# Router norm written once, token-major logits, and 16-bit 0/1 matrices in a decoder block with routed experts

## The diff under test

The norm is written straight into `xn` and TensorE transposes from there; `xn_now` and its copy are gone. The transposed tile becomes the stationary operand of one matmul for each tile with the gate matrix moving, so that the logits come out token-major; the row evacuation and the transposes back are gone. The loops over blocks are unrolled on all three engines. The 0/1 matrices of the choice and of the ranks, the tie-break weights and the matrices that multiply them become float16; ScalarE makes the float16 copies of the constants after the exponential. Ranks, places and probabilities stay float32. The core of the diff:

```diff
-        above = sb("above", [P, HI * P])
-        equal = sb("equal", [P, HI * P])
+        above = sb("above", [P, HI * P], F16)
+        equal = sb("equal", [P, HI * P], F16)
...
-        chosen = sb("chosen", [P, HI * P])
+        low = sb("low", [P, HI * P], F16)
+        tie = sb("tie", [P, HI * P], F16)
+        chosen = sb("chosen", [P, HI * P], F16)
...
-        hit = sb("hit", [P, TILES, E])
-        hit2 = sb("hit2", [P, TILES, E])
+        hit = sb("hit", [P, TILES, E], F16)
+        hit2 = sb("hit2", [P, TILES, E], F16)
+        best = sb("best", [P, TILES], F16)
...
-        onehot = sb("onehot", [P, TILES, E])
+        onehot = sb("onehot", [P, TILES, E], F16)
...
@@ ScalarE @@
-            def evacuate_row(b, par):
-                act.wait_ge(s_row, b + 1)
-                after(act, s_lg, b - 1)
-                act.activation(row[par][:, :], row_ps[par][0:E, :], ACT.Copy).then_inc(s_rowe, 1)
...
+            for b in range(BLOCKS):
+                evacuate(b, b % 2)
+                if b:
+                    take_logits(b - 1, (b - 1) % 2)
+            take_logits(BLOCKS - 1, (BLOCKS - 1) % 2)
             act.wait_ge(s_shift, 1)
             act.activation(logits[:, :, :], logits[:, :, :], ACT.Exp).then_inc(s_exp, 1)
+            act.activation(ident_half[:, :], ident, ACT.Copy).then_inc(s_cast, 1)
+            act.activation(lower_half[:, :], cst[:, C_LOWER:C_LOWER + P], ACT.Copy).then_inc(s_cast, 1)
+            act.activation(ones_half[:, :], cst[:, C_ONES:C_ONES + P], ACT.Copy).then_inc(s_cast, 1)
+            act.activation(rest_half[:, :, :].rearrange("p t e -> p (t e)"), cst[:, C_REST:C_RUN], ACT.Copy).then_inc(s_cast, 1)
...
@@ TensorE @@
-                    mm = pe.transpose(xT_ps[par][:, t, :], xn_now[par][:, t, :], ident)
+                    mm = pe.transpose(xT_ps[par][:, t, :], xn[:, b * BLOCK + t, :], ident)
                 mm.then_inc(s_xT, 1)
 
             def project(b, par):
-
                 pe.wait_ge(s_xTe, b + 1)
-                after(pe, s_rowe, b - 1)
-                pe.matmul(row_ps[par][0:E, :], w_g[:, :], xT[par][:, :, :].rearrange("d t c -> d (t c)"),
-                          start=True, stop=True).then_inc(s_row, 1)
-
-            def turn(b, par):
-
-                pe.wait_ge(s_rowe, b + 1)
                 after(pe, s_lge, b - 1)
-                passed(pe, s_passed_p)
                 for t in range(BLOCK):
-                    mm = pe.transpose(logit_ps[par][:, t, :], row[par][:, t * P:t * P + P], ident[0:E, 0:E])
+                    mm = pe.matmul(logit_ps[par][:, t, :], xT[par][:, t, :], w_g[:, :], start=True, stop=True)
                 mm.then_inc(s_lg, 1)
...
+            for b in range(BLOCKS):
+                transpose(b, b % 2)
+                if b:
+                    project(b - 1, (b - 1) % 2)
+            project(BLOCKS - 1, (BLOCKS - 1) % 2)
...
             for h in range(HI):
-                mm = pe.transpose(lane_ps[:, h, :], chosen[:, h * P:h * P + P], ident)
+                mm = pe.matmul(lane_ps[:, h, :], chosen[:, h * P:h * P + P], ident_half[:, :], start=True, stop=True)
             mm.then_inc(s_sel, 1)
 
             pe.wait_ge(s_onehot, 1)
-            pe.matmul(rank_ps[:, :, :], cst[:, C_LOWER:C_LOWER + P], onehot[:, :, :], start=True, stop=True)
-            pe.matmul(total_ps[:, :, :], cst[:, C_ONES:C_ONES + P], onehot[:, :, :],
+            pe.matmul(rank_ps[:, :, :], lower_half[:, :], onehot[:, :, :], start=True, stop=True)
+            pe.matmul(total_ps[:, :, :], ones_half[:, :], onehot[:, :, :],
                       start=True, stop=True).then_inc(s_rank, 1)
...
@@ VectorE @@
-                dve.wait_ge(s_ln, b + 1)
-                dve.tensor_copy(xn[:, bass.ds(b * BLOCK, BLOCK), :], xn_now[par][:, :, :]).then_inc(s_kept, 1)
...
+            for b in range(BLOCKS):
+                if b == BLOCKS - LAST:
+                    dve.wait_ge(s_rstd, 1)
+                normalise(b)
...
-            link(dve.tensor_tensor(hit2[:, :, :], hit[:, :, :],
-                                   cst[:, C_REST:C_RUN].rearrange("p (t e) -> p t e", e=E), ALU.mult))
-            link(dve.tensor_reduce(first[:, :], hit2[:, :, :], AX.X, ALU.max))
-            dve.tensor_tensor(onehot[:, :, :], hit2[:, :, :], by_tile(first[:, :]), ALU.is_equal).then_inc(s_onehot, 1)
+            dve.wait_ge(s_cast, 4)
+            link(dve.tensor_tensor(hit2[:, :, :], hit[:, :, :], rest_half[:, :, :], ALU.mult))
+            link(dve.tensor_reduce(best[:, :], hit2[:, :, :], AX.X, ALU.max))
+            dve.tensor_tensor(onehot[:, :, :], hit2[:, :, :], by_tile(best[:, :]), ALU.is_equal).then_inc(s_onehot, 1)
```

More of the change, by code:

```diff
@@ L918, in router @@
         mhalf = sb("r_mhalf", [P, LAST * BLOCK])
-        xn_now = [sb(f"r_xn_now{i}", [P, BLOCK, D]) for i in range(2)]
         xn = sb("r_xn", [P, TILES, D])
         xT = [sb(f"r_xT{i}", [P, BLOCK, P]) for i in range(2)]
-        row = [sb(f"r_row{i}", [E, BLOCK * P]) for i in range(2)]
         logits = sb("logits", [P, TILES, E])
@@ L928, in router @@
         flags = sb("flags", [P, 3, HI * P])
-        ones = sb("ones", [P, HI * P])
+        ones = sb("ones", [P, HI * P], F16)
         digits = sb("digits", [P, 3 * DIGITS], I32)
@@ L937, in router @@
         keep = sb("keep", [P, 1], I32)
-        above = sb("above", [P, HI * P])
-        equal = sb("equal", [P, HI * P])
+        above = sb("above", [P, HI * P], F16)
+        equal = sb("equal", [P, HI * P], F16)
         rank = sb("rank", [P, HI * P])
-        low = sb("low", [P, HI * P])
-        tie = sb("tie", [P, HI * P])
-        chosen = sb("chosen", [P, HI * P])
+        low = sb("low", [P, HI * P], F16)
+        tie = sb("tie", [P, HI * P], F16)
+        chosen = sb("chosen", [P, HI * P], F16)
+        ident_half = sb("ident_half", [P, P], F16)
+        lower_half = sb("lower_half", [P, P], F16)
+        ones_half = sb("ones_half", [P, P], F16)
+        rest_half = sb("rest_half", [P, TILES, E], F16)
         n_above = sb("n_above", [P, 1])
@@ L984, in router @@
         total_ps = pb("total_ps", [P, TILES, E])
-        row_ps = [x[:, :, :].rearrange("p t e -> p (t e)") for x in (rank_ps, total_ps)]
         ident = cst[:, C_IDENT:C_IDENT + P]
@@ L999, in router @@
         s_xTe = sem("r_xTe")
-        s_row = sem("r_row")
-        s_rowe = sem("r_rowe")
         s_lg = sem("r_lg")
         s_lge = sem("r_lge")
-        s_kept = sem("r_kept")
         s_moved = sem("r_moved")
@@ L1016, in router @@
         s_half = sem("r_half")
+        s_cast = sem("r_cast")
         s_reach = sem("r_reach")
@@ L1075, in evacuate @@
                 act.wait_ge(s_xT, b + 1)
-                after(act, s_row, b - 1)
+                after(act, s_lg, b - 1)
                 act.activation(xT[par][:, :, :], xT_ps[par][:, :, :], ACT.Copy).then_inc(s_xTe, 1)
-            def evacuate_row(b, par):
-                act.wait_ge(s_row, b + 1)
-                after(act, s_lg, b - 1)
-                act.activation(row[par][:, :], row_ps[par][0:E, :], ACT.Copy).then_inc(s_rowe, 1)
             def take_logits(b, par):
                 act.wait_ge(s_lg, b + 1)
[L1086 to L1099, removed]
+                act.activation(logits[:, b * BLOCK:b * BLOCK + BLOCK, :], logit_ps[par][:, :, :], ACT.Copy).then_inc(s_lge, 1)
+            for b in range(BLOCKS):
[3 more added lines that the diff above has]
+            take_logits(BLOCKS - 1, (BLOCKS - 1) % 2)
             act.wait_ge(s_shift, 1)
             act.activation(logits[:, :, :], logits[:, :, :], ACT.Exp).then_inc(s_exp, 1)
-            act.wait_ge(s_kept, BLOCKS)
+            act.activation(ident_half[:, :], ident, ACT.Copy).then_inc(s_cast, 1)
+            act.activation(lower_half[:, :], cst[:, C_LOWER:C_LOWER + P], ACT.Copy).then_inc(s_cast, 1)
+            act.activation(ones_half[:, :], cst[:, C_ONES:C_ONES + P], ACT.Copy).then_inc(s_cast, 1)
+            act.activation(rest_half[:, :, :].rearrange("p t e -> p (t e)"), cst[:, C_REST:C_RUN], ACT.Copy).then_inc(s_cast, 1)
+            act.wait_ge(s_ln, BLOCKS)
             def move(n, u, again):
@@ L1182, in _ @@
             pe.wait_ge(s_chosen, 1)
+            pe.wait_ge(s_cast, 3)
             for h in range(HI):
-                mm = pe.transpose(lane_ps[:, h, :], chosen[:, h * P:h * P + P], ident)
+                mm = pe.matmul(lane_ps[:, h, :], chosen[:, h * P:h * P + P], ident_half[:, :], start=True, stop=True)
             mm.then_inc(s_sel, 1)
             pe.wait_ge(s_onehot, 1)
-            pe.matmul(rank_ps[:, :, :], cst[:, C_LOWER:C_LOWER + P], onehot[:, :, :], start=True, stop=True)
-            pe.matmul(total_ps[:, :, :], cst[:, C_ONES:C_ONES + P], onehot[:, :, :],
+            pe.matmul(rank_ps[:, :, :], lower_half[:, :], onehot[:, :, :], start=True, stop=True)
+            pe.matmul(total_ps[:, :, :], ones_half[:, :], onehot[:, :, :],
                       start=True, stop=True).then_inc(s_rank, 1)
@@ L1203, in _, with normalise @@
```

(9 more changed lines are left out.)

## What the kernel has to compute

```python
x = x + attn(layernorm(x)); x = x + xattn(ctx, layernorm(x))   # x: 128*64 tokens of 128 features
xt = layernorm(x).reshape(8192, 128)
probs = softmax(xt @ Wg, axis=-1)              # 8 experts
pT = probs.T
_, top_idx = top_k(pT, 1024)                   # each expert takes its 1024 best tokens
sel = zeros((8, 8192), bool).at[arange(8)[:, None], top_idx].set(True)
masked = where(sel, pT, -inf)
tok2exp = where(sel.any(axis=0), argmax(masked, axis=0), argmax(pT, axis=0))
weights = take_along_axis(probs, tok2exp[:, None], axis=1)[:, 0]
for e in range(8):                             # the experts
    out = out + where(tok2exp == e, weights, 0.0)[:, None] * (gelu(xt @ W1[e]) @ W2[e])
x = x + out
```

## Where the time went without the edit

| what | value |
|---|---|
| measured time | 904.45 us |
| the profiled execution: its own time, its span | 904.66 us, 902.7 us |
| busy PE (matmul), DVE, ACT, POOL | 624.6, 673.6, 504.5, 581.3 us |
| router's blocks, first normalisation to the first reduction of the logits | 594.37 to 628.34 us |
| threshold search, first to last count | 634.38 to 677.84 us |
| choice and ranks, to the first place written | 678.78 to 703.68 us |
| granted TensorE clock, 600 to 620 us | 1.00 |
| granted TensorE clock, 640 to 780 us | 0.50 |

### Its profile

One profiled execution on the slowest core, in us unless ns is written; L12 is line 12 of the kernel. 1 busy time (PEld: TensorE's weight loads), 2 busy tenths in 40 slices (PEclk: granted clock), 3 DMA queues, 4 the chain that ended last, 5 costly groups with the idle time before them and its releaser, 6 DMA issues. The chain is left out here.

```text
span 902.7 us, 34400 instructions
## 1 busy us (share of the span) xinstructions
PE 624.6 (69%) x13129; PEld 463.0 (51%) x13129; DVE 673.6 (75%) x1760; ACT 504.5 (56%) x1017; POOL 581.3 (64%) x578
## 2 busy tenths in 40 slices
PE   7769898988988888888878888778102000079991
PEld 3557666666666666566656666533001000068881
DVE  6768989989997889888888887676996422256761
ACT  4547777777776666666766677536000234255650
POOL 5838788787886778878888788600000577637775
PEclk9989999999999999999999999879555555579996
DMA  8960000000001000000000030000000222245550
GB/s 237 319 164 6 0 0 0 0 0 0 0 2 27 16 18 16 14 25 15 13 13 24 14 95 2 3 1 0 0 0 0 75 102 104 94 122 159 162 146 23
DMA packets 50487, 45.41 MB, mean 50 GB/s; under 512 B 13209, under 2 KB 45411, under 8 KB 50428
## 3 DMA queue, kind: packets, MB, share of 16 engines
q1 hardware_dynamic: 45052, 31.94, 13.1%
q0 software_dynamic: 5376, 12.66, 4.0%
HBM read 22.41 MB, written 22.68 MB: 50 GB/s over the span
## 5 line engine op out<-in xcount | busy, mean ns | idle before, releaser
L861 POOL TENSOR_TENSOR logit<-logit,top 128x1024 f32<-128x1024 f32 x128 | 243.0, 1902 | 115.5 <-DVE top L718 115.3
L601 ACT ACTIVATE probT<-probT_ps 128x512 f32<-128x512 f32 x256 | 139.3, 595 | 80.0 <-PE probT_ps L455 79.2
L455 PE MATMUL probT_ps<-cst,logit 128*128 128x128 f32 x1024 | 141.0, 282 | 41.3 <-ACT logit L596 40.2
L596 ACT ACTIVATE logit<-logit 128x1024 f32<-128x1024 f32 x128 | 135.9, 1062 | 47.6 <-POOL logit L861 46.3
L718 DVE TENSOR_REDUCE top<-logit 128x16 f32<-128x1024 f32 x128 | 155.7, 1217 | 2.2
L455 PEld LDWEIGHTS probT_ps<-cst,logit 128*128 128x128 f32 x1024 | 112.4, 142 | 77.3 <-issue 62.3
L1061 POOL DMA_INDIRECT slots<-record,slot_of x64 | 61.7, 964 | 128.6 <-DVE record L1347 109.3
L468 PEld LDWEIGHTS out_ps<-v_bd,probT 128*32 128x32 f32 x8192 | 83.6, 111 | 59.2 <-issue 43.2
L468 PE MATMUL out_ps<-v_bd,probT 128*32 128x18 f32 x8192 | 96.8, 187 | 17.2 <-issue 8.3
L1441 POOL DMA_INDIRECT out<-res,token x72 | 71.3, 990 | 38.0 <-DVE res L1544 20.0
L1457 PE MATMUL f_xT_ps<-cst,f_record 128*128 128x128 f32 x72 | 21.7, 302 | 102.9 <-DMA f_record<-slots 102.5
(11 more groups left out here) (197 smaller groups left out, 1191.3 us busy)
## 6 DMA issues: line engine op xcount, KB each, us to landing
slots<-empty SPq DMA_DIRECT2D x1, 9288.0 KB, 38.0
f_record<-slots SPq DMA_DIRECT2D x72, 129.0 KB
ctx_in<-in_ctx SPq DMA_DIRECT2D x16, 256.0 KB, 2.8
w<-in_L_ffn_W SPq DMA_DIRECT2D x16, 128.0 KB, 2.5
out<-res,token POOLq DMA_INDIRECT x72
slots<-record,slot_of POOLq DMA_INDIRECT x64, 2.6
cst<-in_cst SPq DMA_DIRECT2D x1, 924.0 KB, 7.5
x_all<-in_x SPq DMA_DIRECT2D x2, 256.0 KB, 3.7
```

The lines of the kernel that those rows point to most:

```text
L455: mm = pe.transpose(probT_ps[:, m, :], logit[2 * w + t][:, 2 * m:2 * m + 2, :], ident)
L596: act.activation(logit[2 * w + t][:, :, :], logit[2 * w + t][:, :, :], ACT.Exp).then_inc(s_prob, 1)
L601: act.activation(probT[t][:, 4 * half:4 * half + 4, :], probT_ps[:, 4 * half:4 * half + 4, :], ACT.Copy).then_inc(s_pTe, 1)
L861: pool.tensor_tensor(logit[2 * w + t][:, :, :], logit[2 * w + t][:, :, :], top[2 * w + t][:, :].unsqueeze(2).to_broadcast([P, HEADS, SEQ]) ...
```

## Measured

About level: a run takes 0.33% more time than it did.

The changed kernel takes 908.62 us (median of 18 runs, 905.14 to 912.65) against 905.82 us of the kernel before (18 runs, 902.68 to 909.93): ratio 1.0033, 95% interval 1.0017 to 1.0048. It is slightly slower. The profiled execution took 907.54 us, its span is 905.6 us against 902.7.

What follows compares the result with a forecast made beforehand. TensorE was taken to set the pace in the router's blocks, with the choice and ranks serial. From 904.45 us, 5.5 for the blocks and 4.1 for the 16-bit work were subtracted: 894.8 us, range 890.5 to 898.5.

Steps and rivals of the forecast that it cites:

- the 16-bit part: Choice and ranks, all serial: float16 rank matmuls, transposes of the chosen and VectorE operations together save 4.1 us.
- the clock of the stage: Router's blocks: at full clock a pair of weight loads takes 0.25 us, the logits 1.0 a block, the period 1.59 us.
- The sum: Router's blocks: period 1.59 instead of 1.88 us gives 4.4 us over 15 periods, plus about 1.1 at the end: 5.5 us.
- The way to slower: Router's blocks: TensorE gaps behind VectorE halve the clock, period about 3.2 us, about 919 us; slower by over 0.5%: 0.04.
- what the removed copy was worth: Router's blocks: VectorE's copy and ScalarE's row evacuation run beside TensorE, so removing them gives nothing by itself.
- The wait for the rank matmuls: Ranks: 3.87 us for two matmuls; float16 needs one instruction each instead of two, saving 2.4 us.
- the wait for the transposes of the chosen: Choice: four transposes take 1.12 us, of which 0.5 goes.
- VectorE gives 0.8 instead of 1.2: Choice and ranks: five 16-bit VectorE operations, each like the 0.69 us one, save nothing to half, 1.2 us in all.

## Review

### Why the prediction was wrong

**The main cause of the result.** The kernel is 2.8 us slower (908.62 against 905.82) because the new logits leave TensorE at half clock through the router's blocks. Each transposed tile is loaded as 128x128 weights and then used for only 8 moving columns. In that pattern the granted clock stays at 0.50 (1.2 GHz) for the whole stage, with TensorE busy in every window of 596 to 632 us, where the kernel before, with its transposes and 512-column matmuls, rises to 1.00 (2.4 GHz) in its first blocks. A block takes 2.46 us instead of 1.88 and the stage 7.27 us more; the 16-bit part of the change gives 4.06 back. The same blocks took 1.28 us each while an added burst of wide matmuls ahead of them had the clock at 1.00, so it is the clock that makes them slow and not the loads. Widening the moving matrix to 128 columns, 120 of them useless, with the same loads, brings the clock to 1.00, the block to 1.33 us and the kernel to 891.93 us, 1.7% below the kernel before. With 32 columns the clock stays at half and the kernel takes 911.48 us.

**The step that failed: the clock of the stage.** The prediction costed the new matmuls "at the full clock granted in this stage", 0.25 us for a pair of loads and 1.59 us for a block, and so had the stage gain 5.5 us; it lost 7.27. That clock was read from a mix of work of which the change takes the wide matmuls out. At half clock the eight logit instructions take 1.57 us and the four transposes 0.89 instead of 0.59, 2.46 together, so even the part of the block that the change leaves alone got slower. The Trainium skill ("TensorE: Matmul & The Clock Gate", Part 1: The HAM clock gate) says that "the default state is throttled, and activity releases the throttle". The trace agrees that the stage begins throttled, at 0.50, but a TensorE that the profile shows as busy without a gap from 596 to 632 us was not enough to release it here.

**The sum was mis-sized on the safe side where the clock is up.** Predicted were 1.59 us a block at full clock, from half of a lone pair of loads that took 0.50 us at half clock. In the blocks such a pair takes 0.39 us at half clock (1.57 for four) and 0.20 at full (0.81 for four). A burst of four 512-column matmuls ahead of the blocks raised the clock, and the first blocks then ran at 1.28 us; with 128 columns it was 1.33. So the gain of the idea, 5.5 us in the prediction, would have been larger: with 128 columns the stage takes 26.58 us, 8.9 less than before.

**The way to slower was named with the wrong condition.** The prediction gave half clock as the strongest way to slower, with a period of 3.2 us, 919 us and a chance of 0.04, and tied it to gaps of TensorE behind VectorE. There were no gaps once the blocks ran (596 to 632 us): VectorE finished the norm in 16.5 us and waited 24.73 us for the logits. The run with the burst tells it apart from a bad start: its clock was at 1.00 when the blocks began at 600.92 us and fell back at about 607 us, with no gap since 602.2. And 3.2 us was too dear, twice the overestimated 1.59, where 2.46 was measured: so the stage lost 7.27 us and not 20, and the measured ratio of 1.0033 lies within the 0.5% that the prediction gave a chance of 0.06.

**Right: what the removed copy was worth.** The prediction gave nothing for the copy into the big buffer and for the row evacuation, which run beside TensorE. With the logits alone put back to the row path, and the norm written once, the stage took 35.67 us against 35.49, and the kernel 901.31 us against 906.2. That shows it for the copy; no run took out the row evacuation alone.

**Right: the 16-bit part, 4.1 us predicted, 4.06 measured.** From the last step of the threshold search to the first place written the time falls from 24.90 to 20.84 us. The wait for the rank matmuls falls by 2.74 us (2.4 predicted), the wait for the transposes of the chosen from 1.21 to 0.70 (0.5 predicted), and VectorE gives 0.8 instead of 1.2: three operations go from 0.69 to 0.42 or 0.43 us, while the reduction and the comparison with a broadcast operand stay at 0.69. That the sum fits so well is in part luck, since 0.3 us too little for one term and 0.4 too much for another cancel. The Trainium skill ("VectorE: DVE Perf Modes", The perf-mode tier table) lists 2x for a bf16 `tensor_tensor` in SBUF and 1x for `tensor_reduce`; the trace agrees in kind for float16, with 0.42 against 0.69 for the one and 0.69 in both types for the other. For the mode that packs 16-bit values in pairs the same page of the Trainium skill (What auto-detection actually checks) asks that every tensor be 16-bit with a step of plus or minus one; the comparison, whose broadcast operand repeats an element, agrees with its 0.69 us.

**What stays open.** The runs tell 8 and 32 columns from 128, in this order of work and with these values in the added columns. Every run kept the float32 transposes between the logits, so none tells whether these have a part in it. The runs don't tell how the clock is decided.

### What to carry to other kernels

Don't carry a granted clock over from work that a change takes out: when it replaces wide matmuls by ones that use a whole weight load for few columns, cost the new work at half clock as well, and give that case a real chance. Look at the granted clock beside the busy time, since a TensorE that is busy in every window can still run at half speed, as here. If thin matmuls leave the clock down, idle columns in the moving operand can be cheaper than none: 16 times the columns took the block from 2.46 to 1.33 us, while 4 times changed nothing.

### What the runs showed of the hardware that was not expected

TensorE's busy time and its share of weight loading did not tell its clock: both were at 2.00 of 2.00 us with the clock at 0.50 (8 columns), and 4.00 of 4.00 with the clock at 1.00 (128 columns). At full clock the added columns were nearly free: eight float32 logit instructions took 0.81 us with 8 columns in the burst run and 0.89 with 128, by the distance to the next transposes. At half clock 8 and 32 columns both took 1.57. And in the trace of the burst run a clock that was up fell in the middle of work without a gap, from 1.00 to 0.50 within the window from 606 to 608 us.
